# A graph kernel's front stage in two passes, one-hot forms on another engine, and a selection stage whose marks and weights are issued at other places

## The diff under test

The front's loop over quads becomes two loops. The first one turns the adjacency with and without diagonal, counts neighbours and normalizes the input in four chunks of 16 graphs; the diagonal-free turned form comes from a second matmul and a ScalarE copy instead of a GpSimd product, and all of it is kept (nat, natT) instead of passing through rings. Then the operations on the counts of neighbours run once, on all 64 columns. The second loop does the rest for each quad, in a new order, with the splitting into parts. PT and COUNT1 are written by ScalarE in two activations each, as relu(1 - (value - number)^2), instead of by a VectorE compare. In the selection the orders that a layer of the sort has finished are multiplied by their weights behind the first step of the next layer instead of all at the end, and the marks of the next turn are issued at the beginnings of layers, a fixed share in each, instead of two behind every step.

```diff
+            A_RING, XQ = 6, 16
+            CHUNKS = B // XQ
...
                     def no_self(q):
                         pool.wait_ge(adj_in[q % A_RING], q // A_RING * 16 + 16)
-                        if q >= RING:
-                            pool.wait_ge(pos_ready, q - RING + 1)
-                        G.tensor_tensor(nat[q % RING], A[q % A_RING], off, ALU.mult).then_inc(nat_ready, 1)
-
-                    def no_self_turned(q):
...
+                        G.tensor_tensor(nat[:, quad(q), :], A[q % A_RING], off, ALU.mult).then_inc(nat_ready, 1)
...
+                    for q in range(QUADS):
                         no_self(q)
-                        no_self_turned(q)
+                        if q % 4 == 3:
+                            centre(q // 4)
...
+                    def turn_nat(q):
+                        pe.wait_ge(nat_ready, q + 1)
+                        if q >= 2:
+                            pe.wait_ge(natT_ready, q - 1)
+                        for g in range(QG):
+                            mm = nc.tensor.matmul(turn_nat_bank[q % 2][:, g, :], nat[:, q * QG + g, :], identb[:], start=True, stop=True)
+                        mm.then_inc(turned_nat, 1)
...
                     def rank_and_key(q):
-                        pe.wait_ge(natT_ready, q + 1)
                         if q > 0:
                             pe.wait_ge(rem_ready, q)
-                            pe.wait_ge(key_ready, q)
...
-                    for t in range(QUADS + 1):
-                        if t > 0:
-                            move(t - 1)
+                    for q in range(QUADS + 2):
+                        if q < QUADS:
+                            turn(q)
+                        if 0 < q <= QUADS:
+                            turn_nat(q - 1)
+                        if q >= 2:
+                            sum_degrees(q - 2)
...
+                    rank_and_key(0)
+                    pe.wait_ge(nb_ready, 2)
+                    for t in range(QUADS + 2):
+                        if t >= 2:
+                            slots(t - 2)
                         if t < QUADS:
                             place(t)
-                        if t > 0:
-                            slots(t - 1)
+                        if t + 1 < QUADS:
+                            rank_and_key(t + 1)
                         if t < QUADS:
                             pair_up(t)
-                        if t + 1 < QUADS:
-                            rank_and_key(t + 1)
-                        if 0 < t and t + 2 < QUADS:
-                            turn(t + 2)
+                        if 0 < t <= QUADS:
+                            move(t - 1)
...
+                    def ranks_back(q):
+                        act.wait_ge(counted, q + 1)
+                        if q >= 2:
+                            act.wait_ge(PT_ready, q - 1)
+                        nc.scalar.activation(off_rank[q % 2], rb[:], ACT.Square, bias=minus_number).then_inc(off_ranked, 1)
+                        act.wait_ge(off_ranked, q + 1)
+                        nc.scalar.activation(PT[:, quad(q), :], off_rank[q % 2], ACT.Relu, bias=one, scale=-1.0).then_inc(PT_ready, 1)
+
+                    def counts(q):
...
+                        nc.scalar.activation(off_count[q % 2], cs[:], ACT.Square, bias=minus_number).then_inc(off_counted, 1)
+                        act.wait_ge(off_counted, q + 1)
+                        nc.scalar.activation(COUNT1[:, some].rearrange("n p i e -> n p e i"),
+                                             off_count[q % 2].rearrange("n (p e) i -> n p e i", e=2),
+                                             ACT.Relu, bias=one, scale=-1.0).then_inc(count1_ready, 1)
...
+                    for t in range(QUADS + 2):
+                        if t < QUADS:
+                            ranks_back(t)
+                        if t >= 2:
+                            counts(t - 2)
+                        if t < QUADS:
+                            mid(t)
+                        if t + 1 < QUADS:
+                            hi(t + 1)
+                        if t < QUADS:
+                            lo(t)
                         if 0 < t <= QUADS:
                             keep_moved(t - 1)
...
+                    dve.wait_ge(weighed_nb, QUADS)
+                    V.tensor_copy(nb, degree).then_inc(nb_ready, 1)
+                    dve.wait_ge(nb_ready, 2)
+                    cstep(V.tensor_scalar(key, nb, float(N), back, ALU.mult, ALU.add))
...
-                        V.tensor_scalar(PT[:, quad(q), :], rb[:], number, None, ALU.is_equal).then_inc(PT_ready, 1)
...
-                        V.tensor_scalar(COUNT1[:, some].rearrange("n p i e -> n p e i"), cs[:].rearrange("n (p e) i -> n p e i", e=2),
-                                        number, None, ALU.is_equal).then_inc(count1_ready, 1)
...
                     for t in range(QUADS + 2):
                         if t < QUADS:
                             compare_keys(t)
                             find_removed(t)
-                        if 0 <= t - 2 < QUADS:
-                            scale(t - 2)
-                        if t < QUADS:
                             permute(t)
-                            neighbours(t)
                         if 0 < t <= QUADS:
-                            place(t - 1)
-                        if 0 < t <= QUADS:
-                            variance(t - 1)
-                        if t < QUADS:
-                            node_sums(t)
+                            neighbours(t - 1)
+                        if t >= 2:
+                            place(t - 2)
...
+                        def weigh(orders):
+                            for m in orders:
+                                dve.wait_ge(kept, orders_before[n] + m - t.outputs[0] + 1)
+                                row = t.cells[:, t.home_of[m], :]
+                                nc.vector.tensor_tensor(row, row, t.om[:, m - t.outputs[0], :], ALU.mult).then_inc(weighted, 1)
+
+                        share = -(-3 * len(marks) // (2 * len(t.plan)))
                         for layer, rows in enumerate(t.plan):
+                            for _ in range(share):
+                                if layer > 0 and marks:
+                                    mark(n + 1, marks.pop(0))
...
-                                for _ in range(2):
-                                    if layer > 0 and marks:
-                                        mark(n + 1, marks.pop(0))
+                                if at == 0 and layer > 0:
+                                    weigh(t.final_in[layer - 1])
...
-                        dve.wait_ge(kept, orders_before[n + 1])
-                        for m, w in zip(t.orders, t.homes):
-                            row = t.cells[:, w, :]
-                            nc.vector.tensor_tensor(row, row, t.om[:, m, :], ALU.mult).then_inc(weighted, 1)
+                        weigh(t.final_in[-1])
```

More of the change, by code:

```diff
@@ L338, in stage_front @@
         def stage_front():
-            A_RING, RING = 4, 3
-            number, back, order = take([N, 1]), take([N, 1]), take([N, N])
-            times, last = take([N, N], BF16), take([N, N], BF16)
+            A_RING, XQ = 6, 16
+            CHUNKS = B // XQ
+            number, back, minus_number, one, eps = [take([N, 1]) for _ in range(5)]
+            order, last, times = take([N, N]), take([N, N], BF16), take([N, N], BF16)
             mrow8, mrow = take([N, N // 4]), take([N, N])
@@ L346, in stage_front @@
             A = [take([N, QG, N]) for _ in range(A_RING)]
-            nat, natT = [[take([N, QG, N], BF16) for _ in range(RING)] for _ in range(2)]
-            rem, rem2, above, P, keep = [[take([N, QG, N], BF16) for _ in range(2)] for _ in range(5)]
-            half, cond, up, skip, large, divisor, twice, key = [[take([N, QG]) for _ in range(2)] for _ in range(8)]
+            nat = take([N, B, N], BF16)
+            natT = POS
+            rem, rem2, above, keep = [[take([N, QG, N], BF16) for _ in range(2)] for _ in range(4)]
+            off_rank, off_count = [[take([N, QG, N]) for _ in range(2)] for _ in range(2)]
+            P = [take([N, QG, N], BF16) for _ in range(3)]
+            nb, half, cond, up, skip, large, divisor, twice, key = [take([N, B]) for _ in range(9)]
             at, dist, size, hats = take([N, 1]), take([N, ORDERS]), take([N, ORDERS]), take([N, ORDERS])
@@ L352, in stage_front @@
             total, mean, var, root, rstd = [take([N, B]) for _ in range(5)]
-            eps = take([N, 1])
-            xc, sq, rest, rest2 = [[take([N, QG, C]) for _ in range(RING)] for _ in range(4)]
-            bc, bq = [N, QG, N], [N, QG, C]
+            xc = take([N, B, C])
+            sq = [take([N, XQ, C]) for _ in range(2)]
+            rest, rest2 = [[take([N, QG, C]) for _ in range(2)] for _ in range(2)]
+            bc, bq = [N, QG, N], [N, XQ, C]
             adj_in = [sem(f"fr_adj_in{u}") for u in range(A_RING)]
```

(137 more changed lines are left out.)

185 lines of the change are left out of this document (79 added, 106 removed).

## What the kernel has to compute

```python
h = jnp.maximum(_layernorm(x, axis=-1), 0.0)
x = x + _L0_gnn_ref(h, adj, nodemask, W1, b1, W2, b2)
...                                       # three more layers
def _L0_gnn_ref(x, adj, mask, W1, b1, W2, b2):
    neigh = (adj_ > 0) & ~eye
    rank = jnp.cumsum(ni, axis=-1) - ni
    nb = ni.sum(-1)
    skip = jnp.maximum(jnp.where(nb > T, (nb + K - 1) // K, 1), 1)   # T, K = 10, 2
    rem = neigh & (sk > 1) & (rank % sk == sk - 1) & mask[:, :, None]
    rem = rem | jnp.swapaxes(rem, 1, 2)
    nd = jnp.where(rem, 0.0, adj_) > 0
    s = jnp.sort(jnp.where(nd[..., None], x[:, None, :, :], jnp.inf), axis=2)
    nv = nd.sum(2)
    for tau, w in zip((0.25, 0.5, 0.75), (0.25, 0.5, 0.25)):
        ...                               # interpolate s at tau * (nv - 1), add w times it to agg
    h = jax.nn.relu((x + agg) @ W1 + b1)
    return (h @ W2 + b2) * mask[..., None]
```

## The kernel as it stood

| | before |
|---|---|
| time, median of 3 runs (lowest to highest) | 1460.81 us (1460.3 to 1460.99) |
| profiled execution: own time, span | 1463.81 us, 1462.0 us |
| VectorE (DVE) busy, whole span | 1170.6 us, 80% |
| TensorE (PE) busy, whole span | 940.2 us, 64% |
| ScalarE (ACT), GpSimd (POOL) busy, whole span | 391.9 us, 352.5 us |
| mean granted TensorE clock | 0.782 of full speed |
| VectorE busy in the stretch 60 to 100 us | 38.45 of 40 us |
| TensorE, ScalarE, GpSimd busy in that stretch | 25.31, 10.61, 16.85 us |
| granted TensorE clock in that stretch | 0.62 |
| front's last VectorE instruction begins | 177.23 us |
| selection's first VectorE instruction begins | 184.01 us |

### Profiler output for the unedited kernel

How to read it: one execution, slowest core, us unless ns; L and a number is a source line. 1 busy time by engine, 2 the same in 40 slices (tenths; PEclk the granted TensorE clock), 3 DMA queues, 4 the chain that set the end, 5 groups by cost and what they waited for, 6 DMA issues and landing times. The chain is left out here.

```text
span 1462.0 us, 30622 instructions
## 1 busy us (share of the span) xinstructions
PE 940.2 (64%) x12543; PEld 700.7 (48%) x12543; DVE 1170.6 (80%) x2008; ACT 391.9 (27%) x794; POOL 352.5 (24%) x412
## 2 busy tenths in 40 slices
PE   5565467757868731980378700447878886893998
PEld 3343244433455521830367600235555554893998
DVE  8999769989999988146678699767999999685443
ACT  1222232223222210142288730150000000552332
POOL 3334200000000000404266654171000000795011
PEclk8656578788757555585599855588999999896999
DMA  4100000000000000000000000000000000000001
GB/s 118 30 22 8 1 2 2 2 2 2 2 2 2 2 1 0 0 1 2 1 0 1 1 0 1 11 1 2 2 2 2 2 2 2 1 1 13 9 22 30
DMA packets 22808, 11.30 MB, mean 8 GB/s; under 512 B 11409, under 2 KB 22673, under 8 KB 22673
## 3 DMA queue, kind: packets, MB, share of 16 engines
q1 hardware_dynamic: 22672, 9.39, 2.6%
HBM read 7.28 MB, written 2.10 MB: 6 GB/s over the span
## 5 line engine op out<-in xcount | busy, mean ns | idle before, releaser
L976 DVE TENSOR_TENSOR room<-room 128x512 f32<-128x512 f32 (+4 forms) x213 | 162.7, 768 | 34.4 <-ACT room L923 18.5
L978 DVE TENSOR_TENSOR room<-room 128x512 f32<-128x512 f32 (+4 forms) x210 | 161.7, 771 | 0.7
L2073 PEld LDWEIGHTS x_gat<-PARTS,room 128*128 128x128 bf16 x3840 | 132.6, 99 | 19.6 <-issue 0.8
L2073 PE MATMUL x_gat<-PARTS,room 128*128 128x64 bf16 x3840 | 139.9, 194 | 0.0
L923 ACT COPY room<-se_gat 128x320 f32<-128x320 f32 (+5 forms) x124 | 58.0, 474 | 185.3 <-PE se_gat L876 161.0
L876 PE MATMUL se_gat<-room,PARTS 128*64 128x80 bf16 (+5 forms) x2880 | 107.1, 232 | 0.0
L1017 POOL COPY room<-room 128x256 f32 x16 | 6.4, 402 | 402.8 <-PEq L175 402.8
L900 PE MATMUL se_agg<-room,identf 128*128 128x512 f32 (+2 forms) x144 | 58.8, 570 | 67.1 <-DVE room L990 67.1
L2070 PE MATMUL x_gat<-room 128*128 128x512 bf16 x160 | 62.2, 389 | 54.5 <-DVE room L2118 34.1
L862 PE MATMUL se_gat<-room,onesb 128*128 128x320 bf16 (+5 forms) x124 | 48.2, 389 | 72.0 <-DVE room L956 68.9
L2109 DVE TENSOR_TENSOR room<-room,x_gat 128x1024 f32<-128x1024 f32 x72 | 87.4, 1214 | 0.7 <-PE x_gat L2073 0.7
(11 more groups left out here) (381 smaller groups left out, 2525.4 us busy)
## 6 DMA issues: line engine op xcount, KB each, us to landing
room<-in_adj_dram SPq DMA_DIRECT2D x16, 256.0 KB, 2.9
out_dram<-X SPq DMA_DIRECT2D x16, 128.0 KB, 2.0
room<-in_L_gnn_W_post_dram SPq DMA_DIRECT2D x2, 96.0 KB, 2.4
room<-in_L_gnn_b_dram SPq DMA_DIRECT2D x3, 64.0 KB, 3.2
room<-in_L_gnn_W_dram SPq DMA_DIRECT2D x2, 64.0 KB, 2.0
w<-in_L_gnn_W_dram SPq DMA_DIRECT2D x3, 32.0 KB, 3.3
room<-in_L_gnn_att_W_dram SPq DMA_DIRECT2D x1, 64.0 KB, 2.4
room<-in_L_gnn_W_pre_dram SPq DMA_DIRECT2D x4, 16.0 KB, 2.2
```

Source lines behind the costliest of these rows:

```text
L976: step(nc.vector.tensor_tensor(t.rows(low), t.rows(one), t.rows(other), ALU.min))
L978: step(nc.vector.tensor_tensor(t.rows(high), t.rows(one), t.rows(other), ALU.max))
L2073: mm = nc.tensor.matmul(piece[:, g, :], marks[:, g * N:(g + 1) * N], PARTS[:, part, s * SG + g, :], start=False, stop=True, skip_group_che ...
```

## Expected

The prediction took VectorE to bound the front; 21 us less there and 5 us less in the selection gave 1460.8 - 21 - 5 = 1435 us, with a range of 1418 to 1453 us.

## Timing with the edit

Run time went down by 1.3%.

| | before | after |
|---|---|---|
| time, median (lowest to highest) | 1460.55 us (1459.01 to 1460.99) | 1440.05 us (1439.15 to 1445.65) |
| ratio to before, 95% interval | | 0.987 (0.9843 to 0.9896) |
| profiled execution: own time, span | 1463.81 us, 1462.0 us | 1439.15 us, 1437.3 us |
| VectorE, ScalarE busy, whole span | 1170.6, 391.9 us | 1117.7, 439.5 us |
| front: until the selection's first mark | 184.0 us | 150.7 us (-33.3) |

The change made the kernel faster by 20.5 us of the median, 24.7 us between the two profiled executions. The four rows by stage add up to those 24.7 us, and they do not all go the same way: the front gave 33 us, the selection took 22 us back, and the return, which the diff does not touch, gave 14.5 us.

What follows compares the result with a forecast made beforehand.

Steps and rivals of the forecast that it cites:

- What bounded the front: Front, first 177 us: VectorE is the limit, working through 16 quads of about 10.3 us each almost without a gap.
- The step on the one-hot forms: Front, second pass: the two one-hot forms go from VectorE to ScalarE, taking 12.5 + 11.9 us off VectorE.
- The ring itself: Second pass: ScalarE's 4.1 us a quad behind its ring part, TensorE waiting for its cast; 6.6 us, not VectorE's 5.5.
- Sizes in the front: Front: first pass 46 us, then 16 quads of 6.6 us plus 4 us, 110 us; end near 156 instead of 177.
- The step on the selection: Selection: earlier weights and spread marks save some 5 us of the waits for copies and sums, 18.5 and 8.5 us.
- The strongest way to the other side: Second pass: TensorE-ScalarE ring takes 9 us a quad, front ends about 194 us, kernel 1473 us; chance of slower 0.06.

## Looking back

### Why the prediction was right on the time and wrong on its terms

The forecast was 1435 us, made of 21 us less in the front and 5 us less in the selection; 1440.05 us were measured. The sum came out by luck: the front gave 12 us more than forecast, the selection lost 27 us against the forecast, and a third gain, of 14.5 us in a stage that was not in the sum, made up for the rest. Without that third gain the same kernel would have taken some 1455 us, an estimate from the 1440.05 us and the 14.5 us.

**The main cause of the measured outcome** is the front in two passes, behind which the selection starts 33.3 us earlier, less a selection that takes 21.9 us longer because its marks come late, and a later stage, the return, that ran 14.5 us faster at a higher TensorE clock. With the whole old selection behind the new front the kernel took 0.9731 of the time before, against 0.987 with the changed selection: the first mark stood at 150.1 us, so the front's gain was whole in that kernel as well, and the changed selection lost between 14 us (the two profiled executions) and 20 us (the two ratios) of the total, its faster return included.

**What bounded the front was read rightly.** VectorE was the limit, and taking small operations off it helped. With one compare for each one-hot form put back on VectorE, the front still ended at 150.7 us instead of 149.5 us, so the gain is that of the two passes: the operations on columns done once for 64 columns instead of 16 times for four, and the normalization done while the adjacency is loaded. How it divides between these two no run shows.

**The step on the one-hot forms failed.** The prediction counted 12.5 + 11.9 us taken off VectorE as part of the gain. They came off VectorE and went onto ScalarE, at a place where they cost as much: with the forms a quad takes 5.79 us on VectorE, without them 5.96 us in the ring over ScalarE. The ring itself was foreseen, as a reason not to expect VectorE's own time. That it was the limit is shown by one reordering: with the cast that closes the ring ahead of three casts that do not belong to it, a quad fell to 4.74 us and the front ended 17.5 us earlier. In that order the move does pay, since 4.74 us is less than the 5.79 us that VectorE fills without a wait when it makes the forms.

**Sizes in the front.** A quad was forecast at 6.6 us and took 5.96; the start of the second pass was forecast at 46 us and stood at 49.0. The activations were priced by a cast, 0.567 us; they took 0.674 to 0.721 us, and 0.871 us where the output is written in another order. The Trainium skill, page "ScalarE: Activation LUTs", section "What ACT_TABLE_LOAD costs", gives an activation with a bias per partition about 280 ns plus 0.833 ns an element. By that an estimate for 512 elements is 707 ns, and this trace's 674 to 721 ns agree; the 871 ns are not covered by it. VectorE's own part was priced too high, at 5.5 us, by adding mean durations: eight removal tests take 2.15 us one behind the other, not 8 x 0.343 us, and each operation of 0.68 us starts 0.60 us behind the one before, which makes about 4.5 us. Lastly, 5.5 us of the front's 33.3 us were not in the sum: the wait between the front's end and the first mark, 6.57 us before, became 1.07 us.

**The step on the selection failed, in its sign.** Earlier weights and spread marks were to save 5 us of waits. Instead the selection took 21.9 us longer. The diff spreads the next turn's marks over two thirds of the layers; TensorE can finish the gathers of the next turn only behind its last mark, and sums the present turn only behind those gathers, as its program orders them. In the turn with the longest wait the last mark stood 16 us later than with the old selection behind the same front, the sums began 15 us later, and the next sort waited 12.27 us for them. With the marks alone put back the ratio fell from 0.987 to 0.9746. With all of them at the beginning of the second layer it was 0.9728, with a selection of 401.4 us. The early weights are not the cause: with the weights alone put back at the end of each turn, the selection stayed long (428.0 us).

**The return was not thought of.** It gained 14.5 us with no change in its code, by a granted TensorE clock of 0.97 instead of 0.58. The prediction took what lies behind the selection as unchanged. What held the clock up is open.

**The strongest way to the other side,** a ring of 9 us a quad, did not come: the ring was there, but at 5.96 us.

### What to carry to other kernels

When work moves to an idle engine, write down the ring that the engine stands in, item by item in its program order: an item that nobody in the ring waits for still lengthens it, and moving it behind the item that is waited for can be worth more than moving the work (here the two moved compares were worth about nothing until one reordering brought the front's end 17.5 us forward; the reordering needs the move, since VectorE with the compares had no wait left to give). Before work for the next turn is spread out or delayed, look at what stands behind its consumer on that consumer's engine: here the late marks held back sums that did not need them. And when a total agrees with a forecast, compare it stage by stage; this one agreed within 5 us while its terms were off by 12, 27 and 14.5 us.

### What the runs showed of the hardware that was not expected

TensorE's clock can stay at its lower level through a stage in which the engine is nearly always busy. Windows around the return, the kernel before first, then the kernel after (columns as above):

```profile
580.00:582.00 2.00, 2.00 (x8) 1.65 (x7) 1.56 (x5) 0.00 (x0) 0.00 (x0) 0.68 0.00 0
...
584.00:586.00 2.00, 1.05 (x5) 0.57 (x4) 0.00 (x0) 0.37 (x1) 0.00 (x0) 1.00 0.00 0
586.00:588.00 2.00, 0.97 (x7) 0.74 (x8) 0.00 (x0) 0.37 (x1) 1.90 (x5) 1.00 0.00 0
588.00:590.00 2.00, 2.00 (x12) 2.00 (x12) 0.42 (x1) 0.38 (x1) 0.93 (x3) 0.53 0.00 0
590.00:594.00 4.00, 3.84 (x19) 3.47 (x19) 0.42 (x1) 0.75 (x2) 1.30 (x3) 0.50 0.00 0
```

```profile
570.00:572.00 2.00, 2.00 (x6) 1.55 (x6) 0.14 (x1) 0.00 (x0) 0.00 (x0) 0.50 0.00 0
572.00:574.00 2.00, 1.68 (x8) 1.14 (x6) 0.00 (x0) 0.29 (x1) 0.00 (x0) 0.98 0.00 0
574.00:576.00 2.00, 0.43 (x2) 0.20 (x2) 0.00 (x0) 0.28 (x2) 1.27 (x4) 1.00 0.00 0
576.00:580.00 4.00, 3.77 (x31) 3.32 (x31) 0.84 (x2) 1.30 (x4) 2.82 (x7) 1.00 0.00 0
```

Before, the clock rises to 2.4 GHz during the last sums, is still up when the return's first operations run on TensorE at 586.6 us, falls to 1.2 GHz at about 588 us, and stays there for the rest of the return, although TensorE is then busy for 3.84 of 4 us. After, it rises at 572 us, is up when the return's first operations run at 575.3 us, and stays up. In the four microseconds around the change of stage TensorE was about half idle in both kernels (busy 2.02 us from 584 to 588 before, 2.11 us from 572 to 576 after), so this does not tell the two apart. Two quads of the return take 2.8 us at the higher clock and 4.7 at the lower.

In four profiled executions with the weights early the return took 27.8 to 28.4 us (the changed kernel, the forms on VectorE, all marks at once, the cast first), in three with the weights at the end 42.5 to 42.6 us (before, the weights back, the old selection). That the early sums keep the clock up is a guess that this suggests and that one more profile speaks against: with the weights early and the marks back at their old places the return took 43.6 us.

```profile
560.00:562.00 2.00, 1.12 (x5) 0.64 (x4) 0.00 (x0) 0.37 (x1) 0.00 (x0) 1.00 0.00 0
562.00:564.00 2.00, 0.91 (x4) 0.68 (x5) 0.00 (x0) 0.38 (x1) 1.83 (x5) 0.85 0.00 0
564.00:570.00 6.00, 5.84 (x29) 5.47 (x28) 0.84 (x2) 1.12 (x3) 2.30 (x6) 0.50 0.00 0
```

There the clock rose at about 560 us, during the last sums, and was down again by 564 us. So early weights alone do not decide it, and why the clock holds in one case and falls in the other is left open.
